# A three-stage decoder layer on one core: another fixed order of its blocks, clears moved to the outset, identity turns while the inputs load, and a last group finished in two halves

## The chip, the cores and the metric

The kernel runs on one core of a Trainium2 chip. The metric is device time in microseconds (us) of one execution, lower is better. Runs of the kernel before: 306.73 us in the median of three, 305.71 to 309.19.

## What is computed

32 sequences of 64 tokens with 128 features, all in float32, go through three stages, each added to its input and normalised over the features:

```python
aiv = x @ W_aiv                                   # 128 -> 3 * 1024
a = sigmoid(a_proj + decay_bias); i = sigmoid(i_proj)
input_signal = sqrt(max(1 - a*a, 1e-8)) * (i * v)
h = chunked_scan(a, input_signal)                 # h[t] = a[t] h[t-1] + input[t], per sequence
x = layernorm(x + h @ W_mix + b_mix)              # stage 1: recurrence
p = softmax(where(mask, q k^T / sqrt(8), -1e9)) * mask   # 16 heads of 8
x = layernorm(x + ((p v) @ Wp.T + bp) * mask)     # stage 2: attention on ctx
act = sqrt(softplus(x @ routing_W.T + expert_bias)); top 2 of 8 experts
x = layernorm(x + shared MLP(x) + sum of the chosen experts' silu MLPs)  # stage 3
```

## The kernel before

The 2048 tokens are 16 tiles of 128 (two sequences each), in four groups of four tiles. All inputs are loaded once into SBUF; the loads are issued by SyncE (SP), five small ones by ScalarE. Every engine has one hand-laid list of calls (TensorE L648 to L956, ScalarE L1091 to L1420, VectorE L1681 to L1966, GpSimd L377 to L425) which it works through strictly in order; each call waits on semaphores that the other engines' calls raise. So the order of these lists, written by a planner beforehand, decides what overlaps. PSUM is eight banks, handed from one call to the next by the table `BANKS` and the `after=` arguments.

Stage 1 of a group has eight blocks `ct` of 128 channels. For each, TensorE makes three projections (`project_a`, `project_i`, `project_v`, L473; each shows as two MATMUL and two LDWEIGHTS records), ScalarE two sigmoids (`gate_a` L986, `gate_i` L995), GpSimd a clamp (`clamp` L336), ScalarE a square and a root (L1005, L1011), and VectorE six steps: `gate_input` L1482, `decay` L1491 (a scan over 520 columns), `root_input` L1500, `limit` L1509, `state` L1516 (the second scan). `mix` (L492) contracts the blocks; `residual1` (L1578), GpSimd's `inverse_root` (L343, L346) and `normalise` (L1061, one ACTIVATE for each tile) end the stage.

Stage 2 has eight units for each group (half the heads of a tile): `scores` (L524, L530), `score_max` L1527, `shift` L1537, `exps` L1017, `turn_probs` L542, `probs_copied` L1024, `values` L556, `attend` (L1550, L1554). Keys are spread into `kexp` by 16 small DMAs for each pair of tiles (`spread_keys`, L264 to L275), after `kexp` has been cleared and the transposed context `cT` is there. Values are put into `v2` by GpSimd (`values2`, L360). `turn_attn`, `attn_copied` L1043, `out_proj` L578 and `residual2` L1590 end the stage.

Stage 3: `turn_x2` L586, `x2_copied` L1048, `logits` L595, the routing on VectorE and ScalarE (`route_logits` to `route_combine`, L1607 to L1669, with an exp, a log and a root on ScalarE), `hidden` L607, `silu` L1086, `turn_cf` L614, `combine_copied` L1055, `spread_cf` L623, `weigh` L1679, `experts_out` L644, `residual3` L1599, `inverse_root`, `normalise`, `store`.

ScalarE's functions lie in four tables, and the list holds explicit `table(...)` calls that load another one (61 of them, each an ACT_TABLE_LOAD row; one more load is made for the first copy).

Places that the change touches. `prep(n)` (L434) turns an input on TensorE against the identity matrix; `prep_copy(n)` (L968) copies it out. `prep(0)` is group 0 of x, `prep(1)` the vector of biases (`vec`) that `gate_a` needs. `stage_b_constants` (L1462, on VectorE after `decay(0, 2)`) makes small constants and splits `bp` into three bfloat16 parts (L1454 to L1459); `split_b2` (L1473) does the same eight instructions for `b2` later. `spaces()` (L365, on GpSimd between `clamp(0, 3)` and `clamp(0, 4)`) clears the two buffers of `kexp` and of `v2`:

```python
def spaces():                                                          # L365
    for n in range(2):
        nc.gpsimd.memset(kexp[n][:, :, :, :], 0.0).then_inc(kexp_cleared, 1)
    for n in range(2):
        step(nc.gpsimd.memset(v2[n][:, :, :, :], 0.0))
        step(nc.gpsimd.memset(v2[n][0:S, :, :, DK:VC], 1.0))
        last = nc.gpsimd.memset(v2[n][S:P, :, :, VC + DK:2 * VC], 1.0)
```

Of the kernel before, what the change touches and what calls it, by code (L numbers as in the profile page):

```python
# [20 lines left out]
def decoder_layer(nc, x, ctx_in, mask, w_aiv, decay_bias, w_mix, b_mix, wp, bp, routing_w,  # L21
# [31 lines left out]
    with ExitStack() as stack:  # L53
# [3 lines left out]
        def sem(name):  # L57
# [92 lines left out]
        waiv_in = [sem(f"waiv_in{n}") for n in range(4)]  # L150
# [50 lines left out]
            "prep": "0370354333210",  # L201
            "za": "10076406426573406332146022227627",
            "zi": "42256127722632352177026240600306",
            "zv": "75730631716524471621057120167576",
            "mix": "0333",
            "turned": "3741",
            "x1": "1605",
            "scores": "71061645467541655441634537160476",
            "probs": "75456445067652246722272557535242",
            "values": "0213465214647164",  # L210
            "attn": "6320",
            "out": "4046",
            "x2": "5126",
            "logits": "1013",
            "hidden": "46120070772031037061",
            "cf": "2522",
            "spread": "0762217434134570",
            "y": "1073",
# [5 lines left out]
        parts = MT + 2  # L224

# [3 lines left out]
        def _(sp):  # L229
# [4 lines left out]
            for n in range(4):  # L234
                cols = slice(n * REC // 4, (n + 1) * REC // 4)
                sp.dma_start(waiv_sb[:, :, cols], w3[:, :, cols]).then_inc(waiv_in[n], 16)
# [42 lines left out]
            def store(g):  # L279
                sp.wait_ge(xn_made[3], (g + 1) * TG)  # L280
                sp.dma_start(out_t[:, g * TG:(g + 1) * TG, :], r3[:, :, :]).then_inc(out_done, 16)
# [7 lines left out]
            spread_keys(6)  # L289
            spread_keys(7)  # L290
            store(0)
# [3 lines left out]
            sp.wait_ge(out_done, 16 * GROUPS)  # L295

        @block.gpsimd
        def _(pool):
# [39 lines left out]
            def inverse_root(n, g):  # L338

                pool.wait_ge(dev_made[n], 2 * g + 1)  # L340
                if g:
                    pool.wait_ge(xn_made[n], g * TG)
                nc.gpsimd.tensor_tensor(rstd[n][:, :], ve[n][:, :], minus_half[:, :], ALU.pow).then_inc(root_made[n], 1)  # L343
                pool.wait_ge(root_made[n], g + 1)
                pool.wait_ge(dev_made[n], 2 * g + 2)
                nc.gpsimd.tensor_tensor(drop[n][:, :], less[n][:, :], rstd[n][:, :], ALU.mult).then_inc(rstd_made[n], 1)  # L346
# [18 lines left out]
            def spaces():  # L365
                for n in range(2):
                    nc.gpsimd.memset(kexp[n][:, :, :, :], 0.0).then_inc(kexp_cleared, 1)
                for n in range(2):
                    step(nc.gpsimd.memset(v2[n][:, :, :, :], 0.0))
                    step(nc.gpsimd.memset(v2[n][0:S, :, :, DK:VC], 1.0))  # L370
                    last = nc.gpsimd.memset(v2[n][S:P, :, :, VC + DK:2 * VC], 1.0)
                    if n == 0:
                        step(last)
                last.then_inc(v2_cleared, 1)
                pool.wait_ge(v2_cleared, 1)
# [5 lines left out]
            spaces()  # L381
# [8 lines left out]
            values2(0, behind=(a_clamped, 12))  # L390
            inverse_root(1, 0)
# [3 lines left out]
            clamp(1, 7)  # L395
            clamp(2, 0)
            values2(1, behind=(a_clamped, 17))
            clamp(2, 1)
            clamp(2, 2)
            clamp(2, 3)  # L400
            clamp(2, 4)
            clamp(2, 5)
            values2(2, behind=(a_clamped, 22))
            clamp(2, 6)
            inverse_root(1, 1)
            clamp(2, 7)
            inverse_root(2, 0)
# [1588 lines left out]
```

## Time and profile before

| | |
|---|---|
| median of the three runs | 306.73 us |
| the profiled execution | 306.72 us |
| its span, first to last instruction | 304.9 us |
| TensorE busy | 255.8 us, 84% |
| VectorE busy | 252.8 us, 83% |
| ScalarE busy | 236.2 us, 77% |
| GpSimd busy | 68.0 us, 22% |
| instructions | 4830 |
| ACT_TABLE_LOAD, one | 1283 ns |

The profiled execution is as long as the median, and 1.8 us of it lie outside the span. PE is TensorE (PEld its weight loads, which run beside the matmuls), DVE VectorE, ACT ScalarE, POOL GpSimd, SP SyncE; a q behind the name is the engine's own DMA or instruction queue. A busy share is an average over the span. A row of the timeline has the start in us, the time it lasted in us, engine, line, operation, out<-in with the partitions x elements, how many were merged (xN), and in brackets the idle time of the engine before it with what ended it.

### The profile page before, as it was taken

How to read it: one execution, taken by the hardware profiler on the slowest of the kernel's cores; microseconds unless marked ns; L12 is line 12 of the kernel's file. 1: busy time of each engine (PE TensorE's matmuls, PEld its weight loads, DVE VectorE, ACT ScalarE, POOL GpSimd, SP SyncE). 2: the span in 40 equal slices, each digit the busy share in tenths (PEclk: the TensorE clock that was granted, in tenths of full speed). 3: DMA queues.
4: the chain of work that ended last, by engine and by line, in shares of the span. 5: the costliest groups of instructions: out<-in, count | busy, mean ns of one | idle time of the engine just before them, and what ended most of it. 6: DMA issues, size and time to landing. Idle time of an engine off the chain costs nothing.

```text
span 304.9 us, 4830 instructions
## 1 busy us (share of the span) xinstructions
PE 255.8 (84%) x1474; PEld 132.7 (44%) x1474; DVE 252.8 (83%) x577; ACT 236.2 (77%) x367; POOL 68.0 (22%) x88
## 2 busy tenths in 40 slices
PE   3999868997899999879699799967979899993990
PEld 1443224333344455333334265525546736681470
DVE  2399999999999998998988788998899798743532
ACT  4499689859999998898948998999884467932732
POOL 5287210653513004530000020050000150003001
PEclk9999999999999999999969999999999999997697
DMA  6999000000000000000000000000001000010101
GB/s 192 291 225 196 25 1 2 10 12 12 6 13 4 9 12 0 0 2 8 11 5 12 2 4 0 2 10 11 14 2 37 0 1 3 2 34 0 35 2 34
DMA packets 18533, 9.48 MB, mean 31 GB/s; under 512 B 2757, under 2 KB 18508, under 8 KB 18508
## 3 DMA queue, kind: packets, MB, share of 16 engines
q1 hardware_dynamic: 18448, 9.16, 13.3%
q8 instruction: 12, 0.20, 0.3%
q14 instruction: 13, 0.11, 0.1%
q10 hardware_dynamic: 60, 0.02, 0.0%
HBM read 7.07 MB, written 1.05 MB: 27 GB/s over the span
## 4 chain that ended last, share of the span: by engine, by line
ACT 32%; PE 30%; DVE 18%; issue 15%; POOL 2%; DMA 2%; ACTq 0%; DVEq 0%; SPq 0%; POOLq 0%
PE bank L473 7%; PE bank L644 4%; PE bank L607 4%; ACT r L1061 4%; PE bank L492 3%; PE bank L556 3%; ACT probT L1024 3%; ACT prob L1017 3%; DVE h_buf L1516 2%; ACT q_buf L1005 2%; ACT hs L1086 2%; DVE h_buf L1491 2%; PE bank L530 2%; ACT iv_buf L995 2%; DVE q_buf L1500 2%
## 5 line engine op out<-in xcount | busy, mean ns | idle before, releaser
L473 PE MATMUL bank<-xT,waiv_sb 128*128 128x512 f32 x192 | 97.2, 622 | 11.0 <-DVE iv_buf L1482 4.2
L473 PEld LDWEIGHTS bank<-xT,waiv_sb 128*128 128x128 f32 x192 | 34.0, 194 | 51.9 <-issue 31.2
L336 POOL TENSOR_SCALAR a_buf<-a_buf 128x512 f32<-128x512 f32 x32 | 28.9, 903 | 102.0 <-ACT a_buf L986 100.6
L1491 DVE TENSOR_TENSOR_SCAN h_buf<-a_buf,restart 128x520 f32<-128x520 f32 x32 | 40.4, 1262 | 9.2 <-POOL a_buf L336 9.1
L1516 DVE TENSOR_TENSOR_SCAN h_buf<-a_buf,q_buf 128x520 f32<-128x520 f32 x32 | 40.3, 1261 | 0.1
L343 POOL TENSOR_TENSOR rstd<-ve,minus_half 128x4 f32<-128x4 f32 x12 | 15.6, 1300 | 106.3 <-DVE less L1571 106.0
L492 PE MATMUL bank<-h_buf,wmix_sb 128*128 128x512 f32 x64 | 32.7, 602 | 0.0
L1061 ACT ACTIVATE r<-r,drop,rstd 128x128 f32<-128x128 f32 x48 | 19.7, 481 | 15.5 <-POOL drop L346 15.5
L986 ACT ACTIVATE a_buf<-bank,vec 128x512 f32<-128x512 f32 x32 | 21.8, 687 | 9.3 <-PE bank L473 7.1
L607 PE MATMUL bank<-attnT,w_sb 128*128 128x512 f32 (+1 forms) x40 | 23.7, 694 | 2.4 <-ACT attnT L1048 2.0
L556 PEld LDWEIGHTS bank<-v,probT 128*64 128x64 f32 x512 | 18.0, 140 | 16.5 <-issue 11.4
L556 PE MATMUL bank<-v,probT 128*64 128x18 f32 x512 | 20.8, 215 | 4.4 <-ACT probT L1024 1.8
L542 PE MATMUL bank<-ident,prob 128*128 128x128 f32 x128 | 20.3, 284 | 4.3 <-ACT prob L1017 2.1
L1509 DVE SCALAR_TENSOR_TENSOR q_buf<-h_buf,q_buf 128x520 f32<-128x520 f32 x32 | 23.7, 743 | 0.0
L1500 DVE SCALAR_TENSOR_TENSOR q_buf<-q_buf,iv_buf 128x512 f32<-128x512 f32 x32 | 23.4, 736 | 0.0
L1482 DVE TENSOR_TENSOR iv_buf<-bank,iv_buf 128x512 f32<-128x512 f32 x32 | 21.6, 678 | 1.8 <-PE bank L473 1.8
L1527 DVE TENSOR_REDUCE smax<-bank 128x8 f32<-128x512 f32 x32 | 21.4, 680 | 1.9 <-PE bank L530 1.9
L1537 DVE TENSOR_TENSOR prob<-bank,smax 128x512 f32<-128x512 f32 x32 | 21.9, 686 | 1.3 <-PE bank L542 0.9
L995 ACT ACTIVATE iv_buf<-bank 128x512 f32<-128x512 f32 x32 | 18.9, 597 | 4.3 <-PE bank L473 4.2
L1024 ACT ACTIVATE probT<-bank 128x512 f32<-128x512 f32 x32 | 18.7, 587 | 4.2 <-PE bank L542 2.3
L1017 ACT ACTIVATE prob<-prob 128x512 f32<-128x512 f32 x32 | 19.5, 624 | 3.1 <-DVE prob L1537 2.9
L542 PEld LDWEIGHTS bank<-ident,prob 128*128 128x128 f32 x128 | 14.6, 143 | 16.4 <-issue 8.7
(202 smaller groups left out, 420.6 us busy)
## 6 DMA issues: line engine op xcount, KB each, us to landing
ctx_key<-in_ctx_dram SPq DMA_DIRECT2D x2, 1024.0 KB, 13.7
kexp<-cT SPq DMA_DIRECT2D x128, 8.0 KB
waiv_sb<-in_L_attn_W_aiv_dram SPq DMA_DIRECT2D x4, 384.0 KB, 5.8
x_nat<-in_x_dram SPq DMA_DIRECT2D x4, 256.0 KB, 7.0
ctx_nat<-in_ctx_dram SPq DMA_DIRECT2D x4, 256.0 KB, 4.0
out_dram<-r SPq DMA_DIRECT2D x4, 256.0 KB, 2.3
wmix_sb<-in_L_attn_W_mix_dram SPq DMA_DIRECT2D x1, 512.0 KB, 6.9
w_sb<-in_L_ffn_rW_dram SPq DMA_DIRECT2D x2, 256.0 KB
```

The lines of the kernel that those rows point to most:

```text
L336: nc.gpsimd.tensor_scalar(seqs(a_buf, ct), seqs(a_buf, ct), 1.0, TINY, ALU.min, ALU.max).then_inc(a_clamped, 1)
L473: nc.tensor.matmul(held(what, g * CT + ct)[:, :], waiv_sb[:, part, ct * P:(ct + 1) * P], xT[:, g * TOK:(g + 1) * TOK], start=True, stop=Tr ...
L492: nc.tensor.matmul(held("mix", g)[:, :], wmix_sb[:, ct, :], seqs(h_buf, ct), start=(ct == 0), stop=(ct == CT - 1)).then_inc(mix_done, 1)
L542: last = nc.tensor.transpose(tile(held("probs", U), p), tile(prob[u % PB], p), ident[:, :])
L556: last = nc.tensor.matmul(held("values", T)[b * S:(b + 1) * S, pair * 2 * VC:(pair + 1) * 2 * VC], probT[u % 2][:, p * P + b * S:p * P + ( ...
L607: nc.tensor.matmul(held("hidden", g * (MT + 1) + m)[0:width, :], w1_sb[:, m * P:m * P + width], x2T[:, :], start=True, stop=True).then_inc ...
L1017: nc.scalar.activation(prob[u % PB][:, :], prob[u % PB][:, :], ACT.Exp).then_inc(exp_made, 1)
L1024: nc.scalar.activation(probT[u % 2][:, :], held("probs", U)[:, :], ACT.Copy).then_inc(prob_copied, 1)
L1061: nc.scalar.activation(r[:, t, :], r[:, t, :], ACT.Identity, bias=drop[n][:, t:t + 1], scale=rstd[n][:, t:t + 1]).then_inc(xn_made[n], 1)
L1491: nc.vector.tensor_tensor_scan(h_buf[:, ct, :], a_buf[:, ct, :], restart[:, :], 0.0, ALU.mult, ALU.add).then_inc(g_made, 1)
L1500: nc.vector.scalar_tensor_tensor(seqs(q_buf, qn), seqs(q_buf, qn), CLAMP, toks(iv_buf[:, qn, :]), ALU.max, ALU.mult).then_inc(sig_made, 1)
L1516: nc.vector.tensor_tensor_scan(h_buf[:, ct, :], a_buf[:, ct, :], q_buf[:, n % RING, :], 0.0, ALU.mult, ALU.add).then_inc(h_made, 1)
```

## The change

1. **Order.** The lists of all four engines are laid anew, and with them the table `BANKS` and the `after=` waits. The same blocks are computed, with the same operations. The number of `table(...)` calls goes from 61 to 57. On GpSimd `values2(0)`, `values2(1)` and `values2(2)` stand later; on SP `store(0)` stands before `spread_keys(7)`.
2. **Clears.** `spaces()` is gone. VectorE clears `kexp` right after its other constants at the outset; GpSimd clears `v2` right after its own constants, before `clamp(0, 0)`.
3. **Loads.** The weights W_aiv come in five loads instead of four: the first two hold one block `ct` each, the others two.
4. **Identity turns.** `warm_up` turns the identity matrix on TensorE, four turns a call, into a bank that nobody reads: two calls before `prep(0)`, one after it, two more in the last group.
5. **Halves.** From `turn_attn` on, stages 2 and 3 go by chunks of (4, 4, 4, 2, 2) tiles instead of four groups of four: the last group's end is two chunks of two tiles, which are called 3 and 4 here. Their instructions are half as wide or half as many. `attend` and what comes before it still go by groups.

```diff
-        waiv_in = [sem(f"waiv_in{n}") for n in range(4)]
+        WAIV_PARTS = ((0, 1), (1, 2), (2, 4), (4, 6), (6, 8))
+        CHUNKS = ((0, 4), (4, 4), (8, 4), (12, 2), (14, 2))
...
-            def spaces():
-                for n in range(2):
-                    nc.gpsimd.memset(kexp[n][:, :, :, :], 0.0).then_inc(kexp_cleared, 1)
...
+            for n in range(2):
+                step(nc.gpsimd.memset(v2[n][:, :, :, :], 0.0))
...
             clamp(0, 3)
-            spaces()
             clamp(0, 4)
...
+            def warm_up(n, to, after=None):
+                if n == 0:
+                    pe.wait_ge(ident_made, 1)
+                emptied(after)
+                for t in range(TG):
+                    nc.tensor.transpose(tile(bank[to], t), ident[:, :], ident[:, :])
...
+            warm_up(0, 1)
+            warm_up(1, 4)
             prep(0)
+            warm_up(2, 6)
             project_i(0, 0)
-            prep(1)
             project_a(0, 0)
-            project_a(0, 1, after=(prep_copied, 1))
+            prep(1, after=(prep_copied, 1))
...
+            experts_out(2, 5)
+            turn_attn(3, after=(shifted, 32))
+            turn_probs(3, 4, after=(hw_made, 9))
+            out_proj(3, after=(shifted, 31))
...
+            values(3, 7)
+            turn_x2(3, after=(prob_copied, 31))
+            turn_attn(4, after=(hw_made, 12))
+            logits(3, after=(x2T_made, 4))
...
             silu(2, 4)
             table("natural_log_exp_and_others")
+            exps(3, 4)
+            attn_copied(3)
             exps(3, 5)
+            probs_copied(3, 4)
             exps(3, 6)
-            normalise(3, 1, r3)
+            probs_copied(3, 5)
             exps(3, 7)
...
+            silu(3, 4)
+            table("natural_log_exp_and_others")
+            route_exp(4)
+            normalise3(2)
+            route_ln(4)
+            table("sqrt_and_others")
+            route_sqrt(4)
+            table("silu_and_others")
+            silu(4, 0)
...
             nc.vector.memset(pads(restart[:, :]), GSTART).then_inc(dve_const, 1)
+            for n in range(2):
+                nc.vector.memset(kexp[n][:, :, :, :], 0.0).then_inc(kexp_cleared, 1)
...
+            root_input(0, 0)
+            limit(0, 0)
+            gate_input(0, 2)
+            state(0, 0)
+            gate_input(0, 3)
             decay(0, 2)
             stage_b_constants()
```

In the new lists the place of the earlier `exps(3, 4)`, ahead of `silu(2, 0)`, and of `normalise(3, 1)`, between `exps(3, 6)` and `exps(3, 7)`, is changed as shown: `normalise3(1)` now stands before `exps(3, 0)`. Of the `table(...)` calls 55 stood before `mix_copied(3)`, and 49 stand there now. The exp table is loaded by 15 of the calls before and by 13 now.

## Rows read from the trace of the kernel before

**Rows 1.** Windows: stretch, its length, busy of PE PEld DVE ACT POOL, PEclk, DMA.

```profile
25.60:231.90 206.30, 178.80 (x995) 87.03 (x993) 193.49 (x372) 181.86 (x270) 44.18 (x46) 0.98 0.06 12
75.00:150.00 75.00, 65.88 (x364) 31.24 (x362) 70.88 (x137) 71.08 (x107) 19.29 (x20) 1.00 0.03 7
272.00:304.90 32.90, 18.71 (x91) 12.06 (x89) 13.62 (x72) 12.65 (x25) 3.61 (x6) 0.79 0.06 17
```

**Rows 2.** The page, part 4: the chain that ended last, by engine.

```profile
ACT 32%; PE 30%; DVE 18%; issue 15%; POOL 2%; DMA 2%; ACTq 0%; DVEq 0%; SPq 0%; POOLq 0%
```

**Rows 3.** Timeline of the start, engine by engine.

```profile
4.73 0.60 ACT L975 ACTIVATE xT<-bank 128x512 f32<-128x512 f32 x1 [0.56 <-PE bank L462]
6.42 2.05 PE L473 MATMUL bank<-xT,waiv_sb 128*128 128x512 f32 x2 [1.73 <-DMA waiv_sb<-in_L_attn_W_aiv_dram]
8.40 0.31 PE L450 MATMUL bank<-ident,vec_rows 30*128 30x30 f32 x1
10.51 0.34 PEld L473 LDWEIGHTS bank<-xT,waiv_sb 128*128 128x128 f32 x1 [0.52 <-issue]
12.28 0.19 PEld L473 LDWEIGHTS bank<-xT,waiv_sb 128*128 128x128 f32 x1 [0.24 <-issue]
10.81 0.69 ACT L986 ACTIVATE a_buf<-bank,vec 128x512 f32<-128x512 f32 x1 [1.63 <-PE bank L473]
12.40 1.24 DVE L1491 TENSOR_TENSOR_SCAN h_buf<-a_buf,restart 128x520 f32<-128x520 f32 x1 [9.14 <-POOL a_buf L336]
```

**Rows 4.** Timeline: GpSimd's clear of kexp, stage_b_constants beside it, split_b2 later.

```profile
17.96 4.10 POOL L367 MEMSET kexp<- 128x2048 f32 x2
18.38 1.88 DVE L1466 CAST iota_f<-iota_i 128x32 f32<-128x32 int32 x1
20.35 1.79 DVE L1454 CAST b_part<-bp_rows 81x128 bf16<-81x128 f32 x1
24.87 0.73 DVE L1459 SCALAR_TENSOR_TENSOR bp_bf<-b_part,part_of,bp_bf 81x128 bf16<-81x128 bf16 x2
172.15 0.21 DVE L1454 CAST b_part<-b_rows 81x128 bf16<-81x128 f32 x1
173.84 0.73 DVE L1459 SCALAR_TENSOR_TENSOR b_bf<-b_part,part_of,b_bf 81x128 bf16<-81x128 bf16 x2
```

**Rows 5.** Timeline: GpSimd's last constant, v2 clears (first, last), a VectorE clear.

```profile
5.62 0.16 POOL L330 IOTA iota_i<- 128x32 int32 x1
22.01 1.13 POOL L369 MEMSET v<- 128x1152 f32 x1
25.11 0.21 POOL L371 MEMSET v<- 64x64 f32 x1
2.56 0.49 DVE L1437 MEMSET restart<- 128x520 f32 x1
```

**Rows 6.** Timeline: a ScalarE copy of 128 columns and the table load behind it.

```profile
18.63 0.28 ACT L975 ACTIVATE wpT<-bank 128x128 f32<-128x128 f32 x1
18.93 1.28 ACT L1107 ACT_TABLE_LOAD   x1
```

**Rows 7.** Timeline of the end.

```profile
264.20 1.15 ACT L1017 ACTIVATE prob<-prob 128x512 f32<-128x512 f32 x2
271.63 0.35 DVE L1554 SCALAR_TENSOR_TENSOR attn<-bank,vec,rden 128x128 f32<-128x128 f32 x1
273.50 1.16 PE L578 MATMUL bank<-wpT,attnT 128*128 128x128 f32 x8 [0.47 <-ACT attnT L1043]
274.69 1.13 DVE L1590 SCALAR_TENSOR_TENSOR r<-bank,vec,r 128x128 f32<-128x128 f32 x4
278.61 1.65 ACT L1061 ACTIVATE r<-r,drop,rstd 128x128 f32<-128x128 f32 x4 [5.17 <-POOL drop L346]
291.08 2.48 DVE L1679 TENSOR_TENSOR ctx_nat<-bank,hs 128x512 f32<-128x512 f32 x4 [2.45 <-PE bank L623]
293.20 3.84 PE L644 MATMUL bank<-w_sb,ctx_nat 128*128 128x128 f32 x32
```

More of the change, by code:

```diff
@@ L1790, in _ @@
+            shift(0, 7)
+            state(2, 0)
+            limit(2, 1)
             decay(2, 2)
+            residual1(1)
+            attend(0, 1)
             root_input(2, 2)
-            limit(2, 1)
             gate_input(2, 4)
-            state(2, 0)
+            split_b2()
+            decay(2, 3)
+            root_input(2, 3)
+            limit(2, 2)
             attend(0, 2)
-            residual1(1)
+            state(2, 1)
+            limit(2, 3)
+            state(2, 2)
+            score_max(1, 0)
@@ L1833, in _ @@
+            limit(2, 5)
+            decay(2, 6)
+            route_log(0)
+            state(2, 5)
+            attend(1, 1)
+            decay(2, 7)
+            limit(2, 6)
+            root_input(2, 7)
             route_softplus(0)
-            shift(1, 5)
+            score_max(1, 6)
+            decay(3, 0)
             gate_input(3, 1)
+            limit(2, 7)
+            shift(1, 6)
+            decay(3, 1)
+            state(2, 6)
             route_combine(0)
-            root_input(3, 0)
@@ L1873, in _ @@
-            state(3, 1)
-            score_max(2, 1)
-            shift(2, 1)
-            decay(3, 3)
-            residual3(0)
-            residual2(1)
-            decay(3, 4)
-            gate_input(3, 5)
-            score_max(2, 2)
-            shift(2, 2)
+            weigh(0, 0)
+            limit(3, 0)
+            residual1(2)
+            state(3, 0)
+            decay(3, 3)
+            weigh(0, 1)
+            attend(1, 2)
+            limit(3, 1)
+            weigh(0, 2)
+            gate_input(3, 4)
@@ new lines, in _ @@
+            root_input(3, 3)
+            weigh(0, 3)
+            decay(3, 4)
+            state(3, 1)
+            gate_input(3, 5)
+            score_max(2, 0)
+            attend(1, 3)
+            shift(2, 0)
+            score_max(2, 1)
+            root_input(3, 4)
+            shift(2, 1)
+            decay(3, 5)
+            residual3(0)
+            score_max(2, 2)
+            residual2(1)
+            shift(2, 2)
+            limit(3, 2)
+            gate_input(3, 6)
+            score_max(2, 3)
```

1625 lines of the change are left out of this document (819 added, 806 removed).

## The prediction

> **What bounds the kernel now.** I read the windows first, to see which engine is full where. From 25.6 to 231.9 VectorE (DVE) is busy 193.49 of 206.30 us and so idle 12.8; ScalarE (ACT) is idle 24.4 and TensorE (PE) 27.5 [rows 1]. From 75 to 150 DVE and ACT are level, 70.88 and 71.08 of 75 [rows 1]. After 272 nobody is full: PE 18.71, DVE 13.62, ACT 12.65 of 32.9 [rows 1]. The reader is to see three stretches with three limits: a start that waits for inputs, a long middle in which DVE, with ACT close behind, sets the pace, and an end that is one chain of short steps. The chain that ended last agrees: ACT 32%, PE 30%, DVE 18% [rows 2], so no single engine carries it. Then I read the timelines of the start, of the constants and of the end, since there the change has its own parts.
>
> At the start the first projection runs at 6.42, when its weights land; the turn of the bias vector follows at 8.40, right behind that projection's two passes (6.42 + 2.05 = 8.47, pipelined); the first sigmoid of the decay runs at 10.81, and DVE's first scan only at 12.40, after 9.14 us of idle [rows 3]. PE is also slow there: a weight load of 0.34 us stands 0.52 behind the last, 0.86 us a pass, while at 12.28 it is 0.19 + 0.24 = 0.43 [rows 3]. By the spacing that is half and full clock, 1.2 and 2.4 GHz.
>
> **Start (loads, identity turns, order).** The first weight load is half as big, so it lands before 6.42, but the copied x is ready only at 4.73 + 0.60 = 5.33 [rows 3], and the third call of turns stands before the projection. I take 5.7. Now `project_i(0, 0)` and `project_a(0, 0)` both come before the vector's turn: four passes, 1.7 us at full clock, 3.4 at half, so 7.6 or 9.3 with the pipeline's end. Turn 0.31 [rows 3] and copy (0.28 by the copy of 128 columns [rows 6]) bring the sigmoid to 8.2 or 9.9 instead of 10.81. When the vector lands the trace doesn't show, only that it was there by 8.40; if it lands just then, the sigmoid is at 9.0. I take 2.0 us of gain, between the two, with bounds of 0 (the vector lands later than it did) and 2.6. Whether the turns raise the clock thus moves this term by 1 us or so, not more.
>
> Two clears could eat it. GpSimd clears v2 in 25.11 + 0.21 - 22.01 = 3.3 us, now from 5.78 on [rows 5], done at 9.1, and the first clamp is wanted at 8.8 + 0.7 = 9.5: hidden, barely. DVE clears kexp: 520 columns took 0.49 [rows 5], so 2 x 2048 take about 3.9, from 3.3 to 7.1, long before a scan can start at 10.4; without that cover it would cost 3.9. Should the two clears shut each other out, GpSimd ends at 7.1 + 3.3 = 10.4 and the clamp is 0.9 late, inside the bound. The Trainium skill, "SBUF — State Buffer", section "Who interferes with whom", says that a DVE instruction with at most one SBUF input outside its two-port modes does not contend with GpSimd; by it the clears run side by side and the 0.9 falls away. No row here shows it.
>
> **The clears leave the middle of DVE's work.** While GpSimd cleared kexp (17.96 to 22.06) DVE's small constants stood: three that started at 18.38 let the next begin only at 20.35, and a cast of 0.2 us took 1.79 [rows 4]. The eight split instructions took 20.35 to 25.60 = 5.25 us; the same eight for b2, with no clear beside them, took 172.15 to 174.57 = 2.42 [rows 4]. That is 2.83 lost; with the three before, at 0.2 each against 1.97, 1.4 more: 4.2 in all. Clamps will run beside the constants now, so not all returns; I take 3.5 (bounds 2.0 and 4.2). From here DVE is 2.0 + 3.5 = 5.5 us ahead at the same work. The blocks put before the constants are only moved: the sum of DVE's steps up to `state(3, 7)` is the same in both lists.
>
> **The order in the middle.** Its one hard number is the table loads: 55 before `mix_copied(3)`, 49 now. Each is 1.28 us [rows 6], so ACT has 7.7 us less. How much of that shows depends on who is last: ACT and DVE are level [rows 1], and the loads count only where ACT is. Bounds 0 and 7.7; I take a third, 2.5. The copy ahead of a load ends at 18.63 + 0.28 = 18.91 and the load starts at 18.93 [rows 6]: no gap. The Trainium skill, "ScalarE: Activation LUTs", section "What ACT_TABLE_LOAD costs", puts a switch at 2.66 us with a drain; by it the six are worth 16 us of ACT, a third of it 5.3. The trace's 1.28 stands in my sum. The rest I cost at nothing: `values2` later on GpSimd, which is busy 44.18 of 206.30 [rows 1]; if a pair of values were late, `values` on PE would wait for it. `store(0)` ahead of `spread_keys(7)` on SP: keys of the last two tiles queue behind one chunk's normalising, which is some tens of us before they are used; without that cover, its 1.65 [rows 7]. The fifth load makes those behind it start one issue later, when the first blocks are already fed.
>
> **The end in halves.** The last `attend` ends at 271.63 + 0.35 = 271.98, the span at 304.9: a chain of 32.9 us [rows 7]. Of its steps those that go by tile or by width are halved: `out_proj` 1.16, `residual2` 1.13, `normalise` 1.65 twice, and weighing to the last expert part 291.08 to 297.04 = 5.96 [rows 7]; 11.6 together, 5.8 saved. A copy of 512 columns took 0.60 [rows 3], one of 128 took 0.28 [rows 6], so half width is not half price: some 0.4. The remaining wide steps (three copies, turns, logits, statistics twice) give by that scale about 2.2. Saved 8.0, and 0.6 because one exp less stands ahead of `silu(2, 0)`.
>
> Given back: one more table load before `route_exp(4)`, 1.28 [rows 6] (three more in the end in all, two hidden behind DVE's routing), and `normalise3(2)`, 1.65 [rows 7], between `route_exp(4)` and `route_ln(4)`, half of it under DVE's log steps, 0.8. And a new wait: `attn_copied(3)` stands on ACT behind `exps(3, 4)`, and needs `turn_attn(3)`, which on PE is behind all of `experts_out(2, ...)`. From first weighing to last part that takes about 5.96 [rows 7]. `exps(3, 4)` now takes the slot at 264.20 to 264.8 [rows 7]; the turn comes around 268.5; ACT stands 3.7 us, and queued behind it are three exps and four copies that chunk 4's `attend` needs. `normalise3(1)` (1.65) is no longer among them, so the last `attend` comes 2.5 later rather than 3.7. Net 8.6 - 1.3 - 0.8 - 2.5 = 4.0, and 0.5 for PE, whose granted clock was 0.79 in this stretch [rows 1] and has the other chunk to fill its gaps: 4.5. Bounds: 4.0 lost, if halves cost as much as wholes, and 8.6 gained, if nothing is given back.
>
> **Sum.** 2.0 + 3.5 + 2.5 + 4.5 = 12.5 us off 306.7, which is the profiled execution's own time and the median: 294.2, so 294.
>
> **Rivals.** *The lead is not carried.* ACT, not DVE, may set the pace after 75: both are at 95% [rows 1], and ACT has the larger part of the chain [rows 2]. Then the 5.5 us turn into DVE idle time, and the time is 299.7. Against it: ACT's 24.4 us of idle and its six loads less.
>
> *The halves bring nothing.* The wait at `attn_copied(3)` and the added loads eat the 4.5: 298.7. For it: the steps of 128 columns cost nearly half of those of 512.
>
> *The loads count in full.* If ACT is last wherever a load goes, 7.7 instead of 2.5: 289. A drain at each switch, as the skill's ScalarE page has it, would lead there too; the row shows none.
>
> *Slower: DVE waits for exps.* The new ACT list has 13 switches to the exp table in place of 15, so the exps come in longer batches with sigmoids and roots behind them. In the middle, where group 1's and 2's `shift` and `score_max` stand between the gate steps on DVE, a DVE step that needs something from behind a batch waits for a load and an exp, 1.28 + 0.6 = 1.9 [rows 6, 7]. At each of 13 that is 24.7 us, 319. It decides from 1 us a switch: 13 us, which takes DVE's idle time there from 12.8 to 26 and the time to 307. For it: the order is fixed, so one late step holds all behind it. Against: DVE's present idle of 12.8 in 206 contains the same kind of wait with 15 switches.
>
> **How the numbers follow.** All four parts arrive about as sized: 0.50, 290 to 298. Lead not carried 0.15, halves nothing 0.13, loads in full 0.13, slower 0.09. The likeliest gives 294. The range of 287 to 302 takes in the rivals on the fast side and the two near 300, with their terms 2 us off; left out are the slower case and both near 300 failing together. A measurement of this kernel tells about 1% (3 us) from no change. Faster by more than that (under 303.7): 0.50 + 0.13 + most of 0.15 and 0.13 = 0.86; within 1%: 0.07; slower: 0.07.
>
> **What would show it.** Start: DVE's first scan near 10.4, weight loads spaced 0.43 from about 8 us on. Constants: the bp split in 2.4 to 3.2 us. Middle: `state(3, 7)` some 8 us earlier; DVE idle between the constants and there 10 or less; if it is 18 or more, the lead was lost, and if 26, the slower rival is right. End: ACT idle of 3 to 4 us ahead of `attn_copied(3)`, then 28 us or so from the last `attend` to the last instruction. I am wrong in the end if chunk 4 runs through its steps no faster than the group did, and wrong in the middle if ACT's busy share stays at 88% or under while DVE's falls too.

## The result and the profile after

The kernel after takes 282.59 us (median of 4 executions, 282.55 to 282.77), that before 306.67 beside it: a ratio of 0.9204 (95%: 0.9149 to 0.9259). 294.0 had been predicted, 287 to 302. The direction was right, but 24.1 us came where 12.7 were forecast, and the time lies under the range. Executions of one kernel differ by 0.1 to 4%, with how often TensorE's granted clock falls in them, and the ratios given here leave out those more than 1.5% above the fastest of their kernel.

The windows of the kernel before, cut at DVE's first scan and at the end of `state(3, 7)` (columns as in [rows 1]):

```profile
12.40:233.86 221.46, 193.72 (x1045) 93.58 (x1044) 208.14 (x391) 193.72 (x291) 53.84 (x57) 0.98 0.13 26
233.86:304.90 71.04, 55.01 (x419) 35.99 (x417) 42.40 (x175) 37.55 (x70) 9.31 (x14) 0.90 0.04 12
```

The same of the kernel after, with the stretch from the end of the constants between them:

```profile
9.91:213.91 204.00, 186.78 (x1028) 91.43 (x1026) 201.06 (x389) 185.28 (x284) 40.74 (x49) 1.00 0.15 32
23.35:213.91 190.56, 173.42 (x991) 85.60 (x991) 187.98 (x368) 172.26 (x262) 34.81 (x43) 1.00 0.09 17
213.91:281.00 67.09, 55.97 (x457) 40.07 (x456) 47.81 (x205) 42.12 (x84) 10.51 (x18) 0.93 0.05 13
```

The first scan starts 2.49 us earlier, the end is 3.95 shorter, and 17.46 of the 23.9 us of span went between: 221.46 to 204.00. There DVE's idle time fell from 13.3 (221.46 - 208.14) to 2.9 us. The chain that ended last (part 4 of the page, against [rows 2]) has changed its engine:

```profile
DVE 37%; PE 31%; issue 17%; ACT 11%; DMA 1%; POOL 1%; DVEq 1%; ACTq 0%; POOLq 0%
```

ACT went from 32 to 11%. The timeline of the start after, against [rows 3] and [rows 5]:

```profile
4.93 0.60 ACT L1028 ACTIVATE xT<-bank 128x512 f32<-128x512 f32 x1 [0.75 <-PE bank L481]
5.58 2.05 PE L500 MATMUL bank<-xT,waiv_sb 128*128 128x512 f32 x4
5.75 1.05 POOL L387 MEMSET v<- 128x1152 f32 x1
5.77 1.76 DVE L1514 MEMSET kexp<- 128x2048 f32 x1 [0.38 <-issue]
7.84 0.20 ACT L1028 ACTIVATE vec<-bank 128x30 f32<-128x30 f32 x1 [0.40 <-PE bank L469]
8.77 0.21 POOL L389 MEMSET v<- 64x64 f32 x1
9.19 0.61 POOL L350 TENSOR_SCALAR a_buf<-a_buf 128x512 f32<-128x512 f32 x1 [0.21 <-POOL v L389]
9.91 1.24 DVE L1564 TENSOR_TENSOR_SCAN h_buf<-a_buf,restart 128x520 f32<-128x520 f32 x1 [2.38 <-POOL a_buf L350]
```

Four passes of projection now take 2.05 us, where two did. The clear of v2 ended at 8.98 and the first sigmoid of the decay at 8.76, so the first clamp stood behind the clear and came some 0.2 us late. The constants after, against [rows 4], took 18.33 to 23.35:

```profile
19.29 0.59 DVE L1539 CAST iota_f<-iota_i 128x32 f32<-128x32 int32 x1
20.19 0.52 DVE L1527 CAST b_part<-bp_rows 81x128 bf16<-81x128 f32 x1
22.62 0.73 DVE L1532 SCALAR_TENSOR_TENSOR bp_bf<-b_part,part_of,bp_bf 81x128 bf16<-81x128 bf16 x2
```

Two casts are still two to three times their 0.2 us (clamps run beside them); the split took 3.16 us instead of 5.25.

### The profile page after: what moved, and what is told of

Its sections match the earlier page's. It is cut to its first block, busy times and chain, and to the rows that moved or that the text cites. A ratio compares the mean times of both kernels' runs of the same rounds, so it can differ in the third digit from the quotient of the medians.

```text
span 281.0 us, 4978 instructions
## 1 busy us (share of the span) xinstructions
PE 250.8 (89%) x1509; PEld 136.6 (49%) x1509; DVE 254.6 (91%) x608; ACT 232.8 (83%) x374; POOL 59.0 (21%) x90
## 3 DMA queue, kind: packets, MB, share of 16 engines
HBM read 7.07 MB, written 1.05 MB: 29 GB/s over the span
## 4 chain that ended last, share of the span: by engine, by line
DVE 37%; PE 31%; issue 17%; ACT 11%; DMA 1%; POOL 1%; DVEq 1%; ACTq 0%; POOLq 0%
DVE h_buf L1589 6%; PE bank L672 6%; PE bank L500 5%; DVE h_buf L1564 5%; DVE q_buf L1582 4%; PE bank L635 4%; DVE iv_buf L1555 4%; DVE q_buf L1573 4%; PE bank L583 3%; PE bank L557 3%; PE bank L519 3%; PE bank L569 2%; DVE prob L1610 2%; DVE smax L1600 2%; ACT prob L1070 1%
## 5 line engine op out<-in xcount | busy, mean ns | idle before, releaser
L500 PE MATMUL bank<-xT,waiv_sb 128*128 128x512 f32 x192 | 92.5, 605 | 3.9 <-ACT xT L1028 2.4
L350 POOL TENSOR_SCALAR a_buf<-a_buf 128x512 f32<-128x512 f32 x32 | 25.5, 798 | 111.6 <-ACT a_buf L1039 110.7
L358 POOL TENSOR_TENSOR rstd<-ve,minus_half 128x4 f32<-128x4 f32 (+1 forms) x14 | 14.3, 1018 | 103.4 <-DVE less L1645 103.4
L635 PE MATMUL bank<-attnT,w_sb 128*128 128x512 f32 (+3 forms) x50 | 22.9, 550 | 3.0 <-issue 1.2
L583 PEld LDWEIGHTS bank<-v,probT 128*64 128x64 f32 x512 | 17.0, 137 | 14.7 <-issue 11.7
L1582 DVE SCALAR_TENSOR_TENSOR q_buf<-h_buf,q_buf 128x520 f32<-128x520 f32 x32 | 23.0, 720 | 0.0
L1573 DVE SCALAR_TENSOR_TENSOR q_buf<-q_buf,iv_buf 128x512 f32<-128x512 f32 x32 | 22.4, 700 | 0.0
L569 PE MATMUL bank<-ident,prob 128*128 128x128 f32 x128 | 18.9, 278 | 3.1 <-ACT prob L1070 1.3
L583 PE MATMUL bank<-v,probT 128*64 128x18 f32 x512 | 19.3, 213 | 2.3 <-ACT iv_buf L1048 1.5
```

What stands on the lines that cost most here:

```text
L500: nc.tensor.matmul(held(what, g * CT + ct)[:, :], waiv_sb[:, part, ct * P:(ct + 1) * P], xT[:, g * TOK:(g + 1) * TOK], start=True, stop=Tr ...
L569: last = nc.tensor.transpose(tile(held("probs", U), p), tile(prob[u % PB], p), ident[:, :])
L583: last = nc.tensor.matmul(held("values", T)[b * S:(b + 1) * S, pair * 2 * VC:(pair + 1) * 2 * VC], probT[u % 2][:, p * P + b * S:p * P + ( ...
L635: nc.tensor.matmul(held("hidden", c * (MT + 1) + m)[0:width, 0:CHUNKS[c][1] * P], w1_sb[:, m * P:m * P + width], x2T[:, cols(c)], start=Tr ...
L1573: nc.vector.scalar_tensor_tensor(seqs(q_buf, qn), seqs(q_buf, qn), CLAMP, toks(iv_buf[:, qn, :]), ALU.max, ALU.mult).then_inc(sig_made, 1)
L1582: nc.vector.scalar_tensor_tensor(q_buf[:, qn, :], h_buf[:, ct, :], 1.0, q_buf[:, qn, :], ALU.min, ALU.mult).then_inc(u_made, 1)
```

## The experiments

All kernels were profiled; in the table stand the start of DVE's first scan, the end of `state(3, 7)`, DVE's idle time between the two, the rest of the span (all in us), and the ratio to the kernel before, run beside it. Profiles differ in where the granted clock falls (below); that of a run marked * has several falls, so that only the stretch named in the text is read.

| run | first scan | state(3, 7) ends | DVE idle | rest | ratio (95%) |
|---|---|---|---|---|---|
| before | 12.40 | 233.86 | 13.3 | 71.04 | 1 |
| after | 9.91 | 213.91 | 2.9 | 67.09 | 0.920 (0.915 to 0.926) |
| new_head_old_tail | 9.90 | 213.86 | 2.9 | 71.74 | 0.937 (0.932 to 0.942) |
| old_head_new_tail | 12.02 | 233.01 | 13.4 | 69.49 | 0.983 (0.975 to 0.990) |
| clears_only | 11.92 | 230.70 | 15.0 | 71.00 | 0.983 (0.976 to 0.989) |
| after_old_clears | 9.56 | 217.96 | 2.9 | 67.74 | 0.938 (0.932 to 0.944) |
| after_dve_late | 10.11 | 221.87 | 5.7 | 69.43 | 0.950 (0.942 to 0.958) |
| after_6_loads_more | 9.93 | 213.88 | 2.9 | 66.52 | 0.923 (0.916 to 0.930) |
| after_no_turns | 11.11 | 216.81 | 4.5 | 66.89 | 0.937 (0.929 to 0.944) |
| before_6_loads_fewer | 12.19 | 229.43 | 9.3 | 72.97 | none; 304.2 and 306.8 us |
| clears_12_loads_fewer | 11.72 | 224.32 | 9.0 | 71.08 | 0.970 (0.961 to 0.978) |
| clears_6_real_loads | 11.50 | 239.21 | 23.6 | 71.1 | 1.013 (1.006 to 1.021) |
| after_6_real_loads | 10.15 | 224.09 | 10.9 | 65.81 | 0.962 (0.952 to 0.972) |
| after_12_real_loads* | | | | | 0.974 (0.962 to 0.986) |
| after_6_loads_fewer | 9.91 | 213.77 | 2.9 | 67.2 | 0.923 (0.917 to 0.930) |
| clears_with_turns* | | | | | 0.975 (0.968 to 0.983) |
| clears_12_fewer_swaps* | | | | | 0.973 (0.964 to 0.981) |
| clears_swaps* | | | | | none; 305.6 us in its fastest execution |
| exps_first | 10.40 | 216.17 | 4.5 | 66.53 | 0.920 (0.913 to 0.927) |
| exps_first_normalise_early | 10.00 | 215.14 | 4.5 | 66.76 | 0.922 (0.915 to 0.929) |

**Steps up to state(3, 7), or the end.** Two hybrids, each with one kernel's lists up to `state(3, 7)` and the other's behind it:

```diff
-CHUNKS = ((0, 4), (4, 4), (8, 4), (12, 2), (14, 2))
+CHUNKS = ((0, 4), (4, 4), (8, 4), (12, 4))     # new_head_old_tail; old lists behind state(3, 7)
```

> The kernel after with the steps up to state(3, 7) as they are in it (start, clears, order, 49 loads) and the steps behind in whole groups of four in the order of before. If order, clears and start carry the gain: state(3, 7) ends near 214 and the whole takes 285 to 288. If the order needs the halves to pay: 292 or more. The gains of this kernel and of the one with the old steps and the new end should add to 24 us if the two parts are independent.

> The kernel after with the steps up to state(3, 7) in the order of before, with the clears where before had them, four loads of weights and no turns of the identity; the steps behind it, in halves, in the order of after. If the end in halves is worth what it seems (71.04 to 67.09 us from state(3, 7) to the end), 302 to 303.5. If the halves bring nothing by themselves and the end was only shorter because the new order had more done by then: 306 to 308. If they are worth more than was seen: 300 or less.

In time the two parts add up: `state(3, 7)` ends where its own list puts it (213.86 and 233.01), and the medians are 20.2 and 4.8 us under that of before beside them (288.73 and 304.13 against 308.91), 25 in all where the whole change gave 24.1. In the profiles the new end, halves and their order together, is worth 71.74 - 67.09 = 4.65 us behind the new steps and 71.04 - 69.49 = 1.55 behind the old, where the last `attend` comes 1.6 us later behind `state(3, 7)` (40.91 against 39.31). So with the old steps the end is worth 1.5 to 4.8 us, by profile or by time.

**The clears alone.**

```diff
+for n in range(2):                             # DVE, ahead of its wait for the constants
+    nc.vector.memset(kexp[n][:, :, :, :], 0.0).then_inc(kexp_cleared, 1)
             clamp(0, 3)
-            spaces()                           # v2 is cleared behind iota
```

> The kernel before with one part of the change alone: kexp is cleared by DVE ahead of its wait for the constants, v2 by GpSimd right behind its iota, and the call of spaces() between clamp(0, 3) and clamp(0, 4) is gone. Lists, loads and end are those of before. Theory A (the prediction's): the 3.5 us come out of DVE's constants and are carried, so 303.2 (bp split in 2.4 to 3.2 us, DVE's idle time from the constants to state(3, 7) unchanged near 12.8). Theory B (the clears had knocked the old order out of step, and most of what the middle gained comes from their going): 297 or less, with DVE's idle time there down by 5 us or more. Theory C (the old order loses elsewhere whatever DVE is given): 305 to 307, the lead turning into DVE idle time of 15 to 16 us.

> The kernel after with the clears of kexp and v2 back on GpSimd between clamp(0, 3) and clamp(0, 4), as before. With the old order the clears alone moved state(3, 7) by 3.2 us. If the new order is as tight against DVE, 3 to 5 us later, 286 to 288, with DVE's constants again taking 8 us or so. If the new order lives off the clears being gone (its first blocks stand ahead of the constants), 8 us or more: 291 and up. If it absorbs them: under 1.5 us.

In the old order the constants end at 21.35 in place of 25.60, and a later step shows the lead. Timeline of DVE, kernel before, three steps that wait for PE:

```profile
142.31 0.69 DVE L1482 TENSOR_TENSOR iv_buf<-bank,iv_buf 128x512 f32<-128x512 f32 x1 [1.14 <-PE bank L473]
175.97 0.69 DVE L1578 TENSOR_TENSOR r<-bank,x_nat 128x512 f32<-128x512 f32 x1 [1.40 <-PE bank L499]
187.91 0.69 DVE L1527 TENSOR_REDUCE smax<-bank 128x8 f32<-128x512 f32 x1 [0.33 <-PE bank L530]
```

The same three steps with the clears alone:

```profile
137.96 0.69 DVE L1480 TENSOR_TENSOR iv_buf<-bank,iv_buf 128x512 f32<-128x512 f32 x1 [0.98 <-PE bank L469]
168.48 0.69 DVE L1576 TENSOR_TENSOR r<-bank,x_nat 128x512 f32<-128x512 f32 x1 [0.90 <-PE bank L495]
180.41 0.69 DVE L1525 TENSOR_REDUCE smax<-bank 128x8 f32<-128x512 f32 x1 [0.34 <-PE bank L526]
```

The lead is 4.35 at the first, of which 0.48 is the earlier first scan: 3.9 us for the clears, carried in full through 115 us. It then grows to 7.5, and is 3.16 at `state(3, 7)`. DVE's busy time from the first scan to there fell by 4.3, from 208.14 to 203.82. Back in the new order the old clears cost 4.05. So theory A of the expectation, not B. What made 4.35 into 7.5 and then 3.16 is the next point.

**Falls of the clock.** Windows of the kernel before:

```profile
145.00:151.00 6.00, 3.40 (x31) 1.56 (x24) 5.90 (x16) 5.55 (x10) 0.00 (x0) 1.00 0.06 11
151.00:157.00 6.00, 6.00 (x33) 2.55 (x32) 4.90 (x15) 3.85 (x6) 0.00 (x0) 0.53 0.02 4
157.00:160.00 3.00, 3.00 (x6) 1.22 (x6) 2.96 (x6) 0.69 (x1) 0.00 (x0) 0.79 0.04 8
```

With the clears alone:

```profile
196.00:202.00 6.00, 3.58 (x29) 1.61 (x23) 5.96 (x10) 5.95 (x12) 0.00 (x0) 1.00 0.07 15
202.00:208.00 6.00, 6.00 (x43) 4.42 (x41) 2.71 (x6) 3.94 (x5) 0.00 (x0) 0.53 0.06 11
208.00:214.00 6.00, 6.00 (x12) 2.62 (x11) 4.38 (x26) 3.32 (x6) 0.00 (x0) 0.61 0.06 12
```

Each time PE had waited for others (busy 3.40 and 3.58 of 6 us), and then the granted clock stood near half, 1.2 in place of 2.4 GHz, while PE was full and DVE and ACT fell idle. The first fall costs the kernel before 7.49 - 4.35 = 3.1 us between two steps, the second costs the kernel with the clears 7.50 - 3.16 = 4.3. The profile after has none before 250. But such waits don't always bring a fall. With the clears alone the stretch that came ahead of the first fall looks much the same, 5 us earlier, and the clock stayed at full:

```profile
140.00:146.00 6.00, 3.40 (x26) 1.21 (x25) 5.90 (x16) 5.55 (x9) 0.00 (x0) 1.00 0.06 11
146.00:152.00 6.00, 6.00 (x51) 2.99 (x48) 5.76 (x16) 5.19 (x8) 0.00 (x0) 1.00 0.03 7
```

So what brings a fall, beside the waits, is open. To see whether less waiting keeps it away, turns of the identity were put into PE's list at four places where it waited between 191 and 202:

```diff
+turns(3); turns(3)
 turn_probs(2, 0)       # and ahead of scores(2, 2), project_v(3, 6), values(2, 0)
```

> The old order with the clears moved, and eight sets of four identity turns put into TensorE's list in four places where it waited 0.9 to 1.3 us between 191 and 202 in the profile of the clears alone, into banks that are free by then: ahead of turn_probs(2, 0), scores(2, 2), project_v(3, 6) and values(2, 0). In that profile the granted clock fell to half from 202 to 213 right behind these waits. If the fall is what cost the lead of 7.5 us its 4.3 us after 180: no fall there, state(3, 7) near 226.5, 298 to 300. If the fall only goes with the waits: state(3, 7) as in the clears alone, 230.7, or 1 to 3 us later for the turns' own time. If the fall comes at another place instead: one is seen there, and 301 to 304.

The same windows with the turns:

```profile
196.00:202.00 6.00, 5.73 (x40) 2.84 (x33) 5.97 (x10) 5.96 (x11) 0.35 (x2) 1.00 0.06 12
202.00:208.00 6.00, 5.31 (x55) 3.46 (x53) 5.12 (x21) 5.33 (x7) 0.00 (x0) 1.00 0.06 11
208.00:214.00 6.00, 5.90 (x49) 3.46 (x50) 5.08 (x18) 4.80 (x8) 0.00 (x0) 1.00 0.07 15
```

No fall there; but this profile has one between 145 and 153, where the clears alone had none and the lists are the same, and another from 222 on. As falls come and go without a change, one profile doesn't show that the turns kept this one away. Over whole executions (0.975 against 0.983, with overlapping intervals) the gain isn't settled either.

**Is the new order carried by DVE?**

```diff
 split(bp_rows, bp_bf, "bp", bp_step)
+for n in range(3):
+    nc.vector.memset(flat(hs[:, 0:MT, :]), 0.0).then_inc(kb_made, 1)
+    dve.wait_ge(kb_made, 5 + n)
```

> The kernel after with three clears of 2048 columns of a tile not yet in use put on DVE behind the split of bp, each waited for: some 5.3 us by the 1.76 us of one clear of kexp. This prices DVE's lead in the new order. If the lead is carried to the end one for one: state(3, 7) 5.3 us later, 288. If ACT or PE set the pace in the new order too: under 3 us, 285.5 or less, DVE's idle time falling.

Timeline of the first and the last of the three and of the step behind them:

```profile
24.31 1.76 DVE L1546 MEMSET hs<- 128x2048 f32 x1 [0.49 <-DVE bp_bf L1532]
28.83 1.76 DVE L1546 MEMSET hs<- 128x2048 f32 x1 [0.49 <-DVE hs L1546]
30.62 1.24 DVE L1567 TENSOR_TENSOR_SCAN h_buf<-a_buf,restart 128x520 f32<-128x520 f32 x1
```

The three took 6.78 us (1.76 and 0.49 of idle time ahead of each). At the step on `iv_buf` that after has at 109.76 DVE is 6.86 late (0.20 of it from the first scan), and still 6.8 at 188; a fall of the clock then makes it 7.96 at `state(3, 7)`. So a delay of DVE is carried one for one.

**The turns.** All five `warm_up(...)` calls were left out.

> The kernel after without any of its five sets of identity turns (three ahead of the first projection, two between hidden(3, 1) and hidden(3, 2)). Start: by the prediction the clock at the start is worth 1 us or so, so DVE's first scan at 10.9 in place of 9.91 and state(3, 7) as much later; if the turns are what brought the scan forward at all, 12.4. End: if the two later sets hold TensorE's granted clock, a deeper fall of it after 255 and 1 to 3 us more from state(3, 7) to the end; if they only cost PE their 1.2 us, 0 to 1 us less. In sum 282 to 287. If the turns at the start hold the clock of the middle too (the old order shows falls there, the new one none), a fall below 0.9 somewhere between 25 and 210 us and 3 us more.

The first scan came 1.20 us later. The reason stands in PE's timeline, where the four passes of the first projections take 3.62 us instead of the 2.05 above:

```profile
5.47 3.62 PE L500 MATMUL bank<-xT,waiv_sb 128*128 128x512 f32 x4 [0.69 <-ACT xT L1023]
```

DVE is 1.46 late from the next scans to 188, and 2.90 at `state(3, 7)`, with a fall of the clock to 0.8 in the slices from 184 to 199. That fall isn't the price of the turns: the kernel exps_first, which has them and the same lists up to there, has one at 188 too. The two sets in the end brought nothing to be seen (66.89 against 67.09).

**Table loads taken out.** Lone runs of `gate_sqrt` were computed with the table around them:

```diff
-table("sqrt_and_others")
-gate_sqrt(0, 4)
-table("sigmoid_and_others")
+gate_sqrt(0, 4, ACT.Sigmoid)
```

> The kernel before, same order, with six table loads fewer ahead of mix_copied(3): gate_sqrt(0, 4) is computed with Sigmoid and gate_sqrt(3, 1) and (3, 6) with Exp, that is with the table that is loaded around them, so that the load ahead of each and the load behind it go. These three roots are therefore not roots; the work is otherwise that of before. Theory D (ACT is last wherever a load goes): 7.7 us off, 299.0. The prediction's third: 304.2. Theory E (it is the order of the steps, not the number of loads, that gave the 14 us of the middle): 306 to 307, ACT's idle time up by the 7.7 us.

> The old order with the clears moved (as in the run with the clears alone) and with twelve table loads fewer ahead of mix_copied(3), 43 where the new order has 49: gate_sqrt(0, 4), (1, 4), (1, 5), (2, 6), (2, 7) and (3, 5) are computed with Sigmoid, (3, 1) and (3, 6) with Exp, so these eight roots are not roots. ACT has 15.4 us less to do. If ACT's load of work held the old order back, state(3, 7) ends 10 us or more ahead of the 230.70 that the clears alone gave, near 220. If it is the order of the steps (who waits for whom, whatever ACT has to do): 0 to 4 us, 227 to 231, and 299 to 303 in all; the new order's 213.9 stays out of reach.

> The kernel after with six table loads fewer: gate_sqrt(1, 1), (2, 3), (2, 4), (2, 5), (3, 5) and (3, 6) are computed with Sigmoid (these six are not roots), so the load ahead of each of the three runs and the one behind it go. DVE is busy all but 2.9 us from its first scan to state(3, 7), so by either theory the gain is small: 0 to 2.5 us, state(3, 7) at 211.5 to 214. More than that would say that ACT's loads also stretch DVE's own steps.

Six fewer in the kernel before: 4.43 us at `state(3, 7)`, but 3.1 of that is the fall at 151, which didn't come, and 0.2 the first scan; 1.1 remain. Twelve fewer with the clears: 212.60 us from the first scan in place of 218.78 - 4.3 (its fall) = 214.5, so 1.9 us for 15.4 us of ACT. This profile has a fall of its own, which the one with the clears alone has not:

```profile
66.80:70.20 3.40, 3.36 (x11) 0.94 (x12) 2.62 (x4) 1.83 (x4) 0.72 (x2) 0.50 0.06 12
```

It cost DVE 0.9 us (0.33 behind the clears alone at 66, 1.23 at 75), so that the twelve are worth 2.8. `state(3, 7)` at 224.32 lies between the two cases expected. Six fewer in the new order: 0.14.

**Table loads put in.** A first try issued six of the `table(...)` calls twice.

> The kernel after, with six of its table loads ahead of mix_copied(3) issued twice in a row, so 55 there as in the kernel before; nothing else differs. If the fewer loads made the middle's gain (ACT last wherever a load goes), state(3, 7) ends 7.7 us later, at 221.6, and the whole takes 290. By the prediction's third 2.5 us: 285. If the new order leaves ACT room (ACT is idle 18.3 us there, DVE 2.6), less than 1 us: state(3, 7) near 214 to 215 and 282.6 to 283.6.

It tells nothing of loads: its trace has 58 of them, as that of after, so a second load of the table in place left no row. It is a repeat of after (282.49 us, `state(3, 7)` at 213.88). Then with another table and a use of it:

```diff
+table("natural_log_exp_and_others")
+nc.scalar.activation(spare[:, 0:1], vec[:, 0:1], ACT.Exp)
 table("sigmoid_and_others")
```

> The kernel after, with six more table loads ahead of mix_copied(3), at six of its switches: first another table and one ScalarE step of a single column that uses it, then the table that stood there. 1.28 us and some 0.2 each, 8.9 us of ACT in all, so that the new order has the 55 loads of the old one. If the loads were what made ACT last: state(3, 7) 7 to 9 us later than 213.91, 290. If the new order has room on ACT (idle 18.3 us there): under 2 us, 282.6 to 284.6.

> As the run with six, with twelve: 17.8 us of ACT in all. If ACT is last wherever a load goes: 298 to 300. If the room of 18.3 us takes them up where it lies: under 4 us, up to 286; in between, the part that shows gives the price of a load in the new order, to set against the 0.2 us that one of twelve was worth in the old.

> The old order with the clears moved, and six more loads of another table at six of its switches, each with a ScalarE step of one column that uses it: 8.9 us of ACT, as in the run that put six into the new order. If any fixed order passes a delay of ACT on: state(3, 7) 7 to 10 us later than the 230.70 of the clears alone, 238 to 241, and 310 or more. If only the new order is tight on ACT: under 3 us, 231 to 234, and 303 to 306.

Six cost the new order 10.18 us at `state(3, 7)` (9.9 without the later start) and the old one 8.51 (8.9 without its earlier start), as much as the 8.9 us of ACT or more. But both sums hold falls of the clock: from 174 and from 195 in the new order, four in the old, where the clears alone have one. What the loads did by themselves is read ahead of or between falls. In the new order four of the six stand ahead of the first; the same step in after and with them:

```profile
159.95 0.68 DVE L1573 SCALAR_TENSOR_TENSOR q_buf<-q_buf,iv_buf 128x512 f32<-128x512 f32 x1
164.00 0.68 DVE L1586 SCALAR_TENSOR_TENSOR q_buf<-q_buf,iv_buf 128x512 f32<-128x512 f32 x1
```

DVE is 4.05 late there, 3.8 without the later start, for 5.9 us of ACT. In the old order two loads stand between falls, at 86 and 112, and put DVE back by 3.0 us (0.64 behind at 88, 3.64 at 114 to 128), all of their 3.0. Twelve in the new order took 295.4 us in the fastest execution. DVE's waits in the timeline with the six in the new order, where after has one of 0.38 at `iv_buf` and none at the other:

```profile
112.85 0.69 DVE L1568 TENSOR_TENSOR iv_buf<-bank,iv_buf 128x512 f32<-128x512 f32 x1 [1.34 <-PE bank L501]
148.92 0.26 DVE L1636 RECIPROCAL rden<-bank 128x16 f32<-128x16 f32 x1 [1.20 <-PE bank L584]
```

So in a fixed list a delay of ACT passes on for two thirds or whole, although ACT is idle 18 us there, and a gain hardly at all. My expectation of room on ACT was wrong. What a load is worth to an order laid out without it can't be read from either kind of run.

**DVE's waits covered by swaps.** In six places a step that needs nothing new was put ahead of one that waited:

```diff
-residual1(1)
-attend(0, 3)
 state(2, 1)
+residual1(1)
+attend(0, 3)
```

> The old order with clears moved and twelve loads fewer (the same eight roots not computed as roots), and six places of DVE's list changed: a step that needs nothing new stands ahead of score_max(0, 0) and shift(0, 1), residual1(1), gate_input(2, 7), weigh(0, 2), score_max(2, 0) and route_log(1), in front of which DVE waited 0.78, 0.56, 1.25, 0.72, 0.46, 0.34 and 0.66 us, 4.8 in all. If what the order costs is the sum of such local waits: state(3, 7) ends 4 to 5 us ahead of the 224.32 without the swaps, near 220. If the old order is late as a whole (PE and ACT behind DVE for longer stretches), the waits come back at the next step of the same kind: 0 to 2 us.

> The same six swaps in the kernel with the clears alone, all loads in place. By local waits: state(3, 7) ends 4 us or more ahead of the 230.70 of the clears alone, and as much more where no fall of the granted clock comes in the middle. By lateness as a whole: 230 to 231 with a fall, 226 without one.

`residual1(1)` in the timeline without the swaps:

```profile
114.65 0.69 DVE L1564 TENSOR_TENSOR r<-bank,x_nat 128x512 f32<-128x512 f32 x1 [1.25 <-PE bank L495]
```

and with them, and the next wait of its group:

```profile
114.22 0.69 DVE L1564 TENSOR_TENSOR r<-bank,x_nat 128x512 f32<-128x512 f32 x1
120.97 1.12 DVE L1576 SCALAR_TENSOR_TENSOR r<-bank,vec,r 128x128 f32<-128x128 f32 x4 [0.89 <-PE bank L574]
```

The wait of 1.25 is gone, and 0.89 has come up six us later. From the first scan to the step at 146, ahead of the first fall that only one of the two profiles has, DVE took 133.58 us instead of 135.24: half of the 3.3 us of waits covered by then were won. The whole is no faster (0.973 against 0.970; with all loads 305.6 us in its fastest execution, against 303.0), though with more falls in the profiles. So some of a wait comes back at the next step, and these six swaps didn't make the new order; what more of them would bring wasn't tried.

**The end.** ACT after, around `attn_copied(3)`:

```profile
242.89 0.63 ACT L1070 ACTIVATE prob<-prob 128x512 f32<-128x512 f32 x1
247.02 0.38 ACT L1096 ACTIVATE attnT<-bank 128x256 f32<-128x256 f32 x1 [3.50 <-PE bank L592]
250.73 1.08 ACT L1077 ACTIVATE probT<-bank 128x512 f32<-128x512 f32 x2 [0.81 <-PE bank L569]
```

```diff
 exps(3, 4)
+exps(3, 5)
+exps(3, 6)
+exps(3, 7)
 attn_copied(3)
```

> The kernel after, with ACT's exps(3, 5), (3, 6) and (3, 7) ahead of attn_copied(3) in place of between the copies behind it; they fill the 3.50 us in which ACT stands there for turn_attn(3). If that wait is on the path, the last attend comes 1.5 us earlier and the whole takes 281. If the chain runs elsewhere (through experts_out(2) on PE): 282.3 to 283.

> As the run with the exps first, and normalise3(2) moved from between route_exp(4) and route_ln(4) to behind x2_copied(3), where ACT is idle 1.18 us. If it held route_ln(4) back by 0.8 to 1.0 us as the profile of after shows, 280. If it now holds route_exp(3) back by as much: 281, or 0.5 us more than with the exps alone.

ACT with the exps first:

```profile
245.17 1.67 ACT L1070 ACTIVATE prob<-prob 128x512 f32<-128x512 f32 x3
249.29 0.38 ACT L1096 ACTIVATE attnT<-bank 128x256 f32<-128x256 f32 x1 [1.29 <-PE bank L592]
250.91 0.60 ACT L1077 ACTIVATE probT<-bank 128x512 f32<-128x512 f32 x1 [0.59 <-PE bank L569]
252.84 1.08 ACT L1077 ACTIVATE probT<-bank 128x512 f32<-128x512 f32 x2 [1.32 <-PE bank L569]
```

The wait went from 3.50 to 1.29, but what was saved came back in front of the copies: `turn_probs` stand on PE behind `turn_attn(3)`. The last `attend` ends 39.14 us behind `state(3, 7)` instead of 39.30; the rest is 66.53 instead of 67.09, but the repeat of after has 66.52. With `normalise3(2)` early it is 66.76. Neither beats after.

## Why the prediction was too small, step by step

**Start, right.** 2.49 us against 2.0. The turns are 1.20 of it, where 1 or so was forecast for the clock; how the smaller first load and the order share the rest wasn't measured. The two clears ran side by side, 1.76 us for kexp beside 1.05 for v2, which took 1.13 in the kernel before [rows 5]; the exclusion that would have cost 0.9 didn't come, and the clamp was some 0.2 late. The Trainium skill, "SBUF — State Buffer", section "Who interferes with whom", has it that a DVE instruction with at most one SBUF input outside the two-port modes doesn't contend with GpSimd, and the trace agrees for these clears.

**Clears, right.** 3.5 against 3.16 at the constants, 3.9 and 4.05 in the two runs, carried one for one. That refutes the rival in which the lead is lost; in the old order only a fall of the clock took part of it back.

**The order in the middle, wrong.** This step failed: 2.5 us, bounds 0 to 7.7, where some 13.6 came (17.46 less 3.9 for the clears). I priced the order by its one countable difference, six table loads, and costed all else at nothing (what the later `values2` and the earlier `store(0)` did wasn't tested apart). Along the runs: 221.46 us from first scan to `state(3, 7)`; less the fall of the clock 3.1 and the clears 3.9, 214.5; with twelve loads fewer 212.60, or 211.7 without the fall of that profile; in the new order, with six loads more than that, 204.00. So of the 13.6 us the fall is 3.1; twelve loads fewer, twice what the change takes out, bring 2.8; and the other 7.7 are out of reach of the old order even with fewer loads than the new one has. Of these DVE's idle time is 5.2 (9.0 less 2.9, less 0.9 for the fall). The other 2.5 is busy time (203.60 to 201.06), at the same steps. One part of it is seen in the lists: in the old one eleven DVE steps stand right behind the step whose result they need, in the new one a single one. Timeline, `score_max`, `shift`, `score_max` and a step that needs neither:

```profile
139.62 0.68 DVE L1513 TENSOR_REDUCE smax<-bank 128x8 f32<-128x512 f32 x1
140.34 0.69 DVE L1523 TENSOR_TENSOR prob<-bank,smax 128x512 f32<-128x512 f32 x1
140.95 0.68 DVE L1513 TENSOR_REDUCE smax<-bank 128x8 f32<-128x512 f32 x1
141.54 0.68 DVE L1486 SCALAR_TENSOR_TENSOR q_buf<-q_buf,iv_buf 128x512 f32<-128x512 f32 x1
```

From start to start it is 0.72 us where the result is needed and 0.59 to 0.61 where it isn't; ten such pairs more, at some 0.12 each, make 1.2 us; the other 1.3 wasn't traced. Which moves of the new lists took the idle time away, and how the 7.7 us divide between the order and the loads it was laid out with, stays open: taking loads out of a list gives 0.02 to 0.2 us each, putting them in costs 1.0 to 1.5 without a fall, with the small step that uses them. What I should have priced stood in [rows 1]: DVE's 12.8 us of idle time in the middle, the fall included, of which a better order can take nearly all (from first scan to `state(3, 7)` 13.3 fell to 2.9). That DVE's busy time would fall too, and that the clock fell in the middle, no row of mine showed.

**Loads.** The rival in which they count in full gave 289. Its sum is nearer, but removing twelve gave 2.8 of 15.4 us, so it didn't come that way. A load put in takes ACT 1.28 us and the small step that uses it 0.20, with 0.02 us or less between them and their neighbours, so the 1.28 of [rows 6] stands. The Trainium skill, "ScalarE: Activation LUTs", section "What ACT_TABLE_LOAD costs", has 2.66 us with a drain, by which six loads would be 16 us, an estimate; the traces show no such gap.

**Halves, right in sum by luck.** 4.5 against 3.95, and 4.65 between the kernels that differ in the end alone (after and new_head_old_tail). The wait at `attn_copied(3)` is there (3.50, forecast 3.7), but I charged 2.5 us for what it holds on ACT. The last `attend` came 0.87 later behind `state(3, 7)` (39.31 against 38.44), and moving those steps out of the wait gave 0.16; what was left waited for PE. From the last `attend` to the end it is 27.77 us instead of 33.29: 5.5 saved (with the clock at half for 9 us in the one and 14 in the other), where my other terms come to 7.0 (8.6 - 1.3 - 0.8 + 0.5). Two errors of some 1.5 us cancel. `normalise3(2)`, charged with 0.8, gave nothing when moved, so the 8.6 for the halves, or the 0.5 for PE, was too much. The sign I gave, 28 us behind the last `attend`, came true, but by my own terms it should have read 25.9, 32.9 less 7.0.

**Slower rival, refuted.** DVE's idle time fell to 2.6 us behind the constants, not up to 26.

## What to carry to other kernels

Price a new order of a full engine's work by that engine's idle time and by what its neighbouring steps wait for each other, not by the instructions that it saves elsewhere. In the hand-ordered lists here a delay of DVE passed on whole and one of ACT for two thirds or more, while time taken off ACT hardly showed, so the price of an instruction read by adding one isn't what removing one gives. In every profile read the granted clock slice by slice before two kernels are compared: falls come at other places in kernels with the same lists, and one cost DVE up to 4.3 us here.

## What had not been expected of the hardware

TensorE's granted clock fell to half in the middle of a full kernel, for 7 to 10 us in the two falls shown, behind stretches in which PE had been busy 3.4 to 3.6 of 6 us; the same stretch in another profile (3.40 of 6) was followed by full clock. A DVE clear of 2048 columns had idle time ahead of it: 0.49 us for each of the three put in, so that they took 6.78 us and not 5.3, and 0.38 for the second clear of kexp, which waits for nothing. The scan that waited for the last of the three started 0.03 behind it, so it isn't the wait for a clear that costs.
